# Reordering the head of an attention and expert kernel: rotation weights, tables and the first gate rows

**Trace summary.** The page is one execution under the profiler, slowest core; times in us unless marked ns, Lnnn a source line. Parts: engine busy times, 40 slices in busy tenths (PEclk is TensorE's granted clock), DMA queues, the critical chain, the costliest instruction groups (busy, mean ns, idle before and its releaser), DMA issues.

```text
span 163.6 us, 2451 instructions; the slowest of 8 cores (162.0 to 163.6 us)
## 1 busy us (share of the span) xinstructions
PE 155.6 (95%) x775; PEld 107.1 (65%) x775; DVE 119.3 (73%) x239; ACT 102.8 (63%) x197; POOL 101.3 (62%) x90
## 2 busy tenths in 40 slices
PE   5998999999999999999999999999998999999980
PEld 2356775775564747477455636987875888888970
DVE  3638999999596979789673872568587875699154
ACT  3076989989468776778585955617764491486021
POOL 5694778499679684799830330260069999997021
PEclk9999999999999999999999999999999999999997
DMA  4993451333130301213120234000047998000001
GB/s 126 244 276 131 129 156 35 85 128 95 63 120 20 98 0 33 87 30 104 53 92 1 83 115 129 2 0 2 20 115 264 298 400 318 14 4 0 0 0 66
DMA packets 7765, 16.10 MB, mean 98 GB/s; under 512 B 1156, under 2 KB 2632, under 8 KB 7752
## 3 DMA queue, kind: packets, MB, share of 16 engines
q1 hardware_dynamic: 7176, 14.76, 28.1%
q10 hardware_dynamic: 576, 1.18, 2.6%
HBM read 13.58 MB, written 0.85 MB: 88 GB/s over the span
## 4 chain that ended last, share of the span: by engine, by line
PE 68%; DMA 14%; issue 8%; POOL 3%; DVE 3%; ACT 2%; ACTq 1%; POOLq 0%; DVEq 0%; SPq 0%
PE ps_score L749 8%; PE ps_acc L763 7%; PE ps_score L750 7%; DMA tables_pack<-in_tables 7%; PE ps_guard L705 6%; PE ps_turn L705 4%; DMA k_b<-spill_gate 4%; PE ps_acc L970 3%; PE ps_acc L967 3%; PE ps_acc L968 3%; PE ps_guard L690 2%; PE ps_turn L690 2%; PE ps_turn L944 2%; PE ps_score L944 2%; PE ps_score L950 2%
## 5 line engine op out<-in xcount | busy, mean ns | idle before, releaser
L1089 DVE TENSOR_REDUCE rowmax<-ps_guard 128x1 f32<-128x512 f32 x34 | 22.7, 682 | 8.1 <-PE ps_guard L705 7.9
L1528 POOL TENSOR_TENSOR u_b<-rot_a,u_a 78x512 fp32r<-78x512 f32 x16 | 20.8, 1301 | 10.6 <-ACT u_a L1341 10.5
L1516 POOL TENSOR_TENSOR rot_a<-rot_a,rot_b 128x512 f32<-128x512 f32 x16 | 20.5, 1282 | 5.0 <-DVE rot_b L1085 4.8
L749 PE MATMUL ps_score<-u_a,k_a 128*128 128x512 f32 x56 | 23.0, 412 | 0.1
L750 PE MATMUL ps_score<-u_b,k_b 107*128 107x512 f32 x56 | 22.2, 396 | 0.0
L1582 POOL TENSOR_TENSOR u_b<-prob,u_a 128x512 fp32r<-128x512 f32 x12 | 15.2, 1296 | 10.0 <-ACT u_a L1467 9.8
L1089 DVE TENSOR_REDUCE rowmax<-ps_turn 128x1 f32<-128x512 f32 x30 | 19.9, 682 | 0.1
L1412 ACT ACTIVATE prob<-ps_score 128x512 f32<-128x512 f32 x28 | 16.5, 596 | 4.5 <-PE ps_score L750 4.0
L1412 ACT ACTIVATE over_vals<-ps_score 128x512 f32<-128x512 f32 x24 | 14.1, 594 | 7.2 <-PE ps_score L750 7.2
L763 PE MATMUL ps_acc<-prob,vhead 128*32 128x512 f32 x64 | 16.5, 604 | 0.0
L749 PEld LDWEIGHTS ps_score<-u_a,k_a 128*128 128x128 f32 x56 | 10.5, 188 | 6.6 <-issue 2.3
(11 more groups left out here) (270 smaller groups left out, 403.1 us busy)
## 6 DMA issues: line engine op xcount, KB each, us to landing
k_b<-spill_gate SPq DMA_DIRECT2D x6, 512.0 KB, 7.1
k_a<-spill_gate SPq DMA_DIRECT2D x5, 512.0 KB, 10.7
stage<-in_keys SPq DMA_DIRECT2D x8, 256.0 KB, 3.0
stage<-in_values SPq DMA_DIRECT2D x8, 256.0 KB, 3.1
u_b<-u_a SPq DMA_DIRECT2D x8, 112.0 KB
prob<-in_main SPq DMA_DIRECT2D x1, 643.0 KB, 11.0
tables_pack<-in_tables ACTq DMA_DIRECT2D x1, 512.0 KB, 10.7
spill_k<-u_b SPq DMA_DIRECT2D x2, 256.0 KB, 2.2
```

The lines of the kernel that those rows point to most:

```text
L749: mm(o, k_a[:, slot(h), keys_at], u_a[:, slot(h), :], start=True, stop=False)
L1089: eng.tensor_reduce(rowmax[:, n // TICKS, n % TICKS:n % TICKS + 1], work["guard", n][0], X, ALU.max)\
L1516: eng.tensor_tensor(rot_a[:, h % 2, :], rot_a[:, h % 2, :], rot_b[:, h % 2, :], ALU.add)\
L1528: eng.tensor_tensor(u_b[0:D, slot(h), :], rot_a[0:D, h % 2, :], u_a[0:D, slot(h), :].bitcast(F32), ALU.subtract).then_inc(s["u_lo_done"], 1)
```

**Timings so far.**

| what | value |
|---|---|
| time, median of 3 (lowest to highest) | 165.34 us (165.16 to 166.27) |
| time of the profiled execution | 165.42 us |
| its span, slowest core (all cores) | 163.6 us (162.0 to 163.6) |
| TensorE (PE) busy | 155.6 us, 95% |
| VectorE (DVE) busy | 119.3 us, 73% |
| ScalarE (ACT) busy | 102.8 us, 63% |
| GpSimd (POOL) busy | 101.3 us, 62% |
| chain that ended last: TensorE | 68% of the span |
| chain: transfer of the tables | 7% |
| chain: transfer of the broadcast gate rows | 4% |

**Reference program.**

```python
xn = layernorm(x)
s = complex_attention(xn, Wq, bq, Wk, bk, Wv, bv, Wo, bo)      # one head, width 128
# f: 16 heads of width 8
z = layernorm(xn) * ln1_g + ln1_b
q, k, v = z @ wq, z @ wk, z @ wv
p = pe @ wp                                  # sines and cosines of every distance
att = softmax((q k^T + shifted(q p^T)) * scale)
src = xn + (att @ v) @ wo
x2 = layernorm(src) * ln2_g + ln2_b
sel = sigmoid(x2 @ sel_w)
gate = top-4 of sel per token, zero elsewhere          # 512 x 32
f = src + sum_e gate[:, e] * (relu(x2 @ keys[e]) @ values[e])
out = x + s * silu(f)
```

**Change tried.** The first half of the rotation weights is formed ahead of the transpositions on TensorE, and ahead of the scaling of the transposed input on ScalarE. Its pack comes in two halves, as the second transfer of each queue, where it was one transfer of the ScalarE queue. The two tables come by different queues: cosines as the last transfer of ScalarE's queue, sines in SyncE's queue ahead of the packs `main`, `key_b` and `late`. Two matmuls on constants at the start take the place of four. The second copy of rotation weights (`own_weights(1)`) is issued later. In the expert stage the gate rows run five experts ahead where they ran four ahead, and the first two broadcast rows are sent in a transfer each, with a semaphore for the first.

```diff
-WARM = 4
+WARM = 2
-ROWS_AHEAD = 4
+ROWS_AHEAD = 5
@@ def sent(e)
             at = n % len(sent_room)
+            if e == STORED:
+                return sent_room[at][:, 0, :], (s["first_sent"], 16)
             return sent_room[at][:, (e - STORED) % SENT, :], (s_sent[at], 16 * (n // len(sent_room) + 1))
@@ SyncE
-            for name, src in (("first", first_in), ("front", front_in), ("back", back_in), ("main", main_in),
-                              ("key_b", key_b_in), ("late", late_in)):
+            eng.dma_start(packs["turn"][:, 0:2 * P], turn_in[:, 0:2 * P]).then_inc(s["turn_in"], 16)
+            for name, src in (("first", first_in), ("front", front_in), ("back", back_in)):
+                eng.dma_start(packs[name], src).then_inc(s[f"{name}_in"], 16)
+            eng.dma_start(sin_u, tables_in[:, S:2 * S]).then_inc(s["tables_in"], 16)
+            for name, src in (("main", main_in), ("key_b", key_b_in), ("late", late_in)):
                 eng.dma_start(packs[name], src).then_inc(s[f"{name}_in"], 16)
...
-                if m == 6:
-                    own_weights(1)
...
+                    if q == 0 and n == 5:
+                        own_weights(1)
...
+                if n == 0:
+                    eng.dma_start(sent_room[0][:, 0, :], spill_gate[e, :].partition_broadcast(P)).then_inc(s["first_sent"], 16)
+                    eng.dma_start(sent_room[0][:, 1, :], spill_gate[e + 1, :].partition_broadcast(P)).then_inc(s_sent[0], 16)
+                    continue
@@ TensorE
             wait("first_in", 16)
+            wait("turn_in", 32)
+            turn_weights(0)
             for t in range(T):
                 wait("zn_ready", t + 1)
                 i = tr(ps_turn[:, 0, t * P:(t + 1) * P], zn[:, t, :], ident)
             i.then_inc(s["zT_ps"], 1)
-            wait("turn_in", 16)
-            turn_weights(0)
...
-                if k == STORED:
+                row = k + ROWS_AHEAD - STORED - 4
+                if row == 0:
                     wait("pick_done", 1)
                     wait("gateT_done", 1)
-                if k >= STORED:
-                    gate_row(k - STORED)
+                if row >= 0:
+                    gate_row(row)
@@ VectorE
-                        wait("tables_in", 16)
+                        wait("tables_in", 32)
...
-            eng.tensor_copy(gateT[0:E], gate_rows).then_inc(s["gateT_hi"], 1)
-            wait("gateT_hi", 1)
+            chain(eng.tensor_copy(gateT[0:E], gate_rows))
@@ ScalarE
-            for name, src in (("turn", turn_in), ("key_a", key_a_in), ("tables", tables_in)):
-                eng.dma_start(packs[name], src).then_inc(s[f"{name}_in"], 16)
+            eng.dma_start(packs["turn"][:, 2 * P:4 * P], turn_in[:, 2 * P:4 * P]).then_inc(s["turn_in"], 16)
+            eng.dma_start(packs["key_a"], key_a_in).then_inc(s["key_a_in"], 16)
+            eng.dma_start(cos_u, tables_in[:, 0:S]).then_inc(s["tables_in"], 16)
...
             wait("first_in", 16)
+            turn_weights(0)
             wait("zT_ps", 1)
             eng.activation(xfT[:, :], ps_turn[:, 0, :], ACT.Identity, bias=norms[:, 1:2], scale=norms[:, 0:1])\
                 .then_inc(s["xfT_ready"], 1)
-            turn_weights(0)
```

**Predicted.** The head was taken as a chain of latencies, with TensorE the limit from the first fused gate until near the end. Gains of 0.45 (tables) and 0.9 us (gates) gave about 1.35, so 164.0 us, range 163.0 to 165.2.

**Effect.** New time over old: 1.0294, so slower.

The changed kernel takes 170.26 us (median, 170.08 to 171.44) against 165.3 us before; the ratio is 1.0294, with a 95% interval of 1.027 to 1.0318. It is slower by almost 3%. The ratios are worked out from the executions outside the chip's slower state alone, so they can differ a little from the quotient of two medians.

What follows compares the result with a forecast made beforehand.

Steps and rivals of the forecast that it cites:

- Tables earlier: Head: tables split and sent ahead of the main pack let the first rotation start sooner; 0.4 to 0.5 us reaches the end.
- First gate rows sent singly: Expert stage: single rows land earlier, the fused gate starts 1.0 us sooner, and about 0.8 to 1.0 us holds.
- The rotation weights leave the stretch between transposition and query: Head: the first query, waiting mostly for the transposed input, starts perhaps 0.1 us before its 9.16 us.
- Two warm matmuls instead of four: Kernel start: TensorE idles before the weights land; if the clock falls back, 166.5 us; slower by over 1% had 0.09.
- the price: Head, if the clock falls back: weights delay the transpositions and the query's 1.10 us about doubles, some 2.5 us in all.

**Why the prediction was wrong.**

The prediction gave 164.0 us, a small gain; the kernel took 170.26 us instead of 165.3. The main cause is the smallest line of the diff: two matmuls on constants at the start instead of four. After them TensorE stood idle for 1.8 to 2.7 us, and on all eight cores it then did the first query and the keys at half rate, 0.86 us a pass instead of 0.43. With four put back into the changed kernel it took 166.73 us, and every core's first query took 1.10 us instead of 2.05; with two instead of four as the only change to the kernel before, the time rose from 165.48 to 167.84 us. By the ratio to the kernel before, four warm matmuls took it from 1.0294 to 1.0066, and the rotation weights back behind the transpositions took it on to 1.0015, which can't be told from no change.

- **Tables earlier, so the rotation starts 0.4 to 0.5 us sooner.** The mechanism was right on the slowest core: VectorE's wait for the tables is gone, and from first rotation product to first guard it is 3.97 us instead of 4.27. The size was 0.30, because VectorE's first operand was ready 0.60 us after the product's start and not 0.50, and 0.19 of TensorE's 0.49 us wait at the guard stayed. It could hardly move the time, because only two of the eight cores (5 and 6) waited for the tables, and three other cores reached the first guard as late or later without such a wait (16.57, 16.23 and 16.21 us, against 16.20 on the slowest core).
- **First gate rows sent singly, 0.9 us.** Right in size where the wait stood: from first guard to end 146.6 us instead of 147.4, and the wait is gone. But it stood on three of eight cores, and with this part alone the kernel took 165.28 us against 165.48, a difference within the measurement. One core's trace was taken for all eight; where it was late, another core was nearly as late for another reason.
- **The rotation weights leave the stretch between transposition and query, a gain of 0.1 us.** This step failed. It looked at what leaves the stretch and not at what the transpositions now stand behind. The weights need the identity pack and both halves of their own; with a half pack put ahead of it, the identity pack landed at 7.2 to 8.1 us on the eight cores, 5.5 to 6.4 us after its issue, where it had taken 2.8 to 5.2. So the transpositions, which wait behind the weights, began at 10.49 us on the slowest core where they began at 7.09. Part of that is the half rate; with four warm matmuls in the changed kernel they began at 8.2 to 10.0 us on the eight cores, against 6.6 to 8.2 before. Moving the weights back behind the transpositions, with four warm matmuls, took the kernel from 166.73 to 165.98 us, and the mean first guard from 17.43 to 16.56.
- **Two warm matmuls instead of four, nothing in the sum.** This is the step that failed most. The sum held no term for it; the prediction named it as the strongest way to slower, at 2.5 us, but gave a loss of over 1% a chance of 0.09. The half rate costs about 4.2 us on the slowest core, since it holds through the weights, the transpositions, both queries and the keys, up to 17.9 us, where the price counted the weights and the first query. The price rested on one core: there the eight warm passes took 5.09 us, with the faster ones from some 4.4 us on. The other cores of the same trace said otherwise: on six of the eight they took 5.78 to 6.69 us, on core 1 nearly all at half rate. The two warm matmuls of the changed kernel end at 5.44 us on seven of the eight cores, with four passes at 0.85 us a pass.

Sum between the slowest cores before and after: +4.2 for the half rate (an estimate), +1.8 for wait and order, -0.3 for the tables, -0.8 for the gates, together +4.9 us, the difference of the spans (168.5 against 163.6).

The Trainium skill, "TensorE: Matmul & The Clock Gate", Part 1 on the clock gate, says that the throttled state is the default and activity releases it. The trace of the kernel before agrees: the first passes take 0.86 us and later ones 0.43. In the changed kernel two more warm matmuls were worth 3.5 us (170.26 to 166.73), although no result depends on them.

What stays open is what decides it on a given core. The changed kernel shows two ways: on cores 0, 4, 5 and 6 the weights went at half rate from their start, as the warm matmuls had; on cores 1, 2, 3 and 7 they started at full rate, and the granted clock fell to 0.50 between 8.4 and 9.4 us. The idle time alone doesn't decide: with two warm matmuls in the kernel before, a wait of 1.05 us was followed by half rate on one core, and waits of 1.2 and 1.4 us were not on two others; with four warm matmuls and the weights behind the transpositions, a wait of 2.1 us was followed by full rate. How many warm matmuls would be best wasn't tried.

**What to carry to other kernels.**

Work on constants that keeps TensorE busy until its first inputs land is not spare: before taking it out, read over all cores how long the first matmuls stay at half rate and what TensorE will wait for next. An operation put first in an in-order engine's sequence puts its own inputs' landing ahead of everything behind it, so compare that landing with the time at which the old first operation could start. A wait that is worth removing should be looked for on all cores, since the time is that of the slowest, and the slowest changes.

**What was not expected of the hardware.**

- The granted clock column showed the half rate on some cores only. On cores 1, 2, 3 and 7 of the changed kernel, whose weights started at full rate, it reads 0.50 from a point between 8.4 and 9.4 us up to one between 15.3 and 16.2 us. On cores 0, 4, 5 and 6, where the passes were at half rate from the start of the warm matmuls on, it reads 1.00 over the same slow passes (0.86 us instead of 0.43); there only the durations of one operation in two stretches show the rate.
- Half rate could come some time after the idle stretch: on core 7 of the changed kernel the first two passes of weights took 0.70 us, the next two 1.00, and the query 2.05.
- A transfer of 72 KB came about 2 us later for 128 KB put ahead of it in its queue: on the slowest cores it was issued at 1.19 us and landed 4.0 us later before the change, and was issued at 1.66 and landed 6.2 us later after it. With this pack ahead again in the changed kernel, it landed 2.8 to 4.2 us after its issue on the eight cores. Why 128 KB cost so much wasn't separated.
